# Centring first and scaling behind the products: one transformer block on eight cores

## The chip, the cores and the metric

The kernel runs on all eight NeuronCores of one Trainium2 chip. Each core takes 256 of the 2048 tokens and computes the whole block for them; the cores exchange nothing, and all of them read the same weights. A time is the device time in microseconds of the slowest core. Engines are TensorE (PE, its weight loads PEld), VectorE (DVE), ScalarE (ACT), GpSimd (POOL) and SyncE (SP), each with an instruction queue of its own that is worked off in order; semaphores tie them together.

## The reference

Tokens have 512 features. The block is a norm, a branch with a series in powers of a gate plus a gated feed-forward layer, a residual sum, a second norm and a linear layer whose weights are stored quantised. Cut to what is computed:

```python
def layernorm(x):                                   # no gain, no offset
    return (x - mean(x)) / sqrt(var(x) + 1e-5)

def branch(h):                                      # h: tokens x 512
    up   = h @ up_w.T                               # 128 wide
    delta = h @ gate_w.T - local_point
    out  = up @ local_approx_output.T
    for m in 1..6:                                  # exp(m*log|delta| - disc[m]) with its sign
        t = delta**m * exp(-disc[m]) * up
        if m > 4: t = t * (abs(delta) <= 2.5)
        out = out + t @ fuse_weight[:, :, m-1].T
    ffn = (silu(h @ ffn_gate_w.T) * (h @ ffn_up_w.T)) @ ffn_down_w.T    # 1248 wide
    return out + ffn

x = x + branch(layernorm(x))                        # x: (4, 512, 512)
w = (qweight - zeros) * scales                      # groups of 32
x = x + layernorm(x) @ w.T + bias
```

## The kernel before, in words

**Tiles and precision.** A core holds its 256 tokens as two tiles of 128 tokens (tile 0 and tile 1) with the features along the free axis. TensorE turns them, so that the features lie on the partitions in four blocks of 128 (`xT`); blocks 0 and 1 are called near, 2 and 3 far. Every product is made in three: each operand is split into a high part (a rounded copy made by ScalarE) and a low part (the rest, made by VectorE as operand minus high part), and high x high, low x high and high x low are summed. That holds for tokens, weights, the gated hidden values and the powers.

**Steps.** The work behind the first norm is a row of eleven steps (`STEPS`). Step s has a pair of weight blocks, gate and up, of 128 columns each, for one chunk of the hidden layer (`chunk_of`); step 2 is the branch (`BRANCH_STEP`), with the up and gate weights of the series; the last two, 9 and 10, share the remainder of the hidden layer, one for each token tile (`TAIL_STEP`, `tail_gate_up`). A full step is 24 products of 256 columns into one PSUM bank, its first half the gate, its second half the up value. Two steps later (`DOWN_LAG`) six down products of 512 columns add the chunk to the sums of the two tiles. Step 0 alone is computed with the tokens as the stationary operand, tile by tile and by near and far blocks (`first_term`, `first_gate_up`), so that it can begin before all has arrived; its result is turned back (`turn_first_h`). Behind the steps come the products of the series (`fuse`), with the turn of the tail's hidden values in between (`turn_tail`), the last down products, the second norm and the linear layer in three parts (`linear`).

**The order on each queue is written out by hand.** SP issues all loads in one order: two tiles of tokens, the four halves of the first two steps' weights, then the pairs and thirds (down weights) in turn, each into a slot that the low part of an earlier weight has set free, then the quantised weights. ScalarE and VectorE run a loop over s, in which `before` is s - 1. On ScalarE (lines 407 to 421) an iteration is: high part of a power, SiLU of step `before`, high part of its third, high part of its h, and high part of the weights of step s + 2. On VectorE (lines 795 to 811) it is: the gated product of step `before` (line 707), a power (734), the low part of a power (746, 748), the low part of the third (687), the low part of h (718), and the low part of the weights of step s + 2 (677). The high part of h on ScalarE waits for the gated product, and the weights of step s + 2 stand behind it on ScalarE's queue. In iterations 10 and 11 VectorE also centres the two halves of the quantised weights.

**The opening.** VectorE takes mean and variance of tile 0, then of tile 1 (`stats`), GpSimd raises variance + eps to the power -1/2 (`inv_std`), and VectorE centres and scales in one pass per part (`first_norm`, line 776): near half of tile 0, far half of tile 0, tile 1. TensorE turns each part (line 442), with products of ones as warm-up in between (line 450); ScalarE copies the high parts out of PSUM (line 316) and splits the weights (lines 324 and 337); the first products (line 476) wait for the high part of tile 0's near half and for the high part of the first weights.

## Time and profile before

| | |
|---|---|
| device time, median of 3 runs | 74.63 us (74.35 to 75.78) |
| the profiled execution | 74.89 us; span of its slowest core, core 2, 73.1 us |
| spans of cores 0 to 7 | 72.0, 72.4, 73.1, 71.9, 72.5, 71.5, 72.4, 72.7 us |
| mean granted TensorE clock | 1.000 on six cores, 0.995 and 0.996 on cores 1 and 7 |
| busy on core 2 | PE 67.9 us (93%), DVE 55.6 (76%), ACT 36.1 (49%), POOL 7.6 (10%) |
| share of the chain that ended last | PE 84%, DMA 9%, others 1% or less each |
| median from issue to landing | a pair of weights (512 KB) 11.4 us, tokens 3.5 us |

The span runs from a core's first instruction to its last; the device time of the same execution is 1.8 us longer. Busy shares are averages over the span. The chain is followed back from the last instruction: at each step to what released it, or to the instruction before it on its engine. Times in the views are microseconds from the start of the span.

### The profile page before, as it was taken

To read this page: it belongs to the slowest core of one execution; us is meant where nothing else is said; L and a number is where in the kernel's file an instruction comes from. 1 tells how busy PE (TensorE), PEld (TensorE's weight loads), DVE (VectorE), ACT (ScalarE), POOL (GpSimd) and SP (SyncE) were. 2 spreads that over 40 slices of the span, in tenths; PEclk is the share of its full clock that TensorE was granted. 3 is DMA by queue.
4 is the path that set the end of the run, shared out by engine and by line. 5 is a ranking of instruction groups with operands and counts; after the bars stand their busy time and mean duration, and the time that the engine had idled before them with its cause. 6 is when DMAs were issued, how large, how long until landed. Compare 5 with 4: busy or idle time off the path is not lost.

```text
span 73.1 us, 1157 instructions; the slowest of 8 cores (71.5 to 73.1 us)
## 1 busy us (share of the span) xinstructions
PE 67.9 (93%) x415; PEld 58.2 (80%) x415; DVE 55.6 (76%) x105; ACT 36.1 (49%) x68; POOL 7.6 (10%) x17
## 2 busy tenths in 40 slices
PE   4995599999999999999999999999999999999950
PEld 1323389999898999899999989898888888888940
DVE  1078479787786999999979769699899996378730
ACT  6201495847719797967649195817324702004000
POOL 4024001900000000000000000000000001803600
PEclk9999999999999999999999999999999999999999
DMA  0869999999999999999999972000000000000052
GB/s 0 212 159 250 316 285 291 314 327 305 289 364 313 339 346 317 279 334 341 349 305 316 243 175 76 1 0 0 0 0 9 0 0 0 0 0 0 0 215 72
DMA packets 5189, 13.05 MB, mean 179 GB/s; under 512 B 576, under 2 KB 832, under 8 KB 5056
## 3 DMA queue, kind: packets, MB, share of 16 engines
q1 hardware_dynamic: 5184, 12.98, 57.6%
q8 instruction: 3, 0.05, 0.3%
q14 instruction: 2, 0.02, 0.1%
HBM read 12.46 MB, written 0.52 MB: 178 GB/s over the span
## 4 chain that ended last, share of the span: by engine, by line
PE 84%; DMA 9%; SPq 1%; DVE 1%; ACT 1%; issue 0%
PE sum_bank L435 32%; PE gu_bank L457 31%; DMA gu_raw<-first 9%; PE gu_bank L595 8%; PE gu_bank L542 7%; PE gu_bank L476 3%; PE sum_bank L476 2%; SPq L266 1%; PE turn_bank L442 1%; DVE out_sb L825 1%; PE turn_bank L520 1%; ACT gu_w L324 1%; PE gu_bank L442 0%; PE turn_bank L512 0%
## 5 line engine op out<-in xcount | busy, mean ns | idle before, releaser
L457 PE MATMUL gu_bank<-xT_hi,gu_w 128*128 128x256 f32 x128 | 18.7, 280 | 0.0
L457 PEld LDWEIGHTS gu_bank<-xT_hi,gu_w 128*128 128x128 f32 x128 | 16.9, 188 | 0.4
L435 PE MATMUL sum_bank<-down_w,hT 128*128 128x512 f32 x60 | 15.4, 392 | 0.0
L435 PEld LDWEIGHTS sum_bank<-down_w,hT 128*128 128x128 f32 x60 | 10.8, 188 | 1.9
L677 DVE TENSOR_TENSOR gu_w<-gu_raw,gu_w 128x1024 fp32r<-128x1024 f32 (+1 forms) x9 | 10.7, 1191 | 1.8 <-ACT gu_w L337 1.8
L435 PE MATMUL sum_bank<-fuse_w,rT 128*128 128x512 f32 x42 | 10.4, 395 | 0.0
L457 PE MATMUL gu_bank<-xT_lo,gu_w 128*128 128x256 f32 x64 | 10.0, 279 | 0.0
L337 ACT ACTIVATE gu_w<-gu_raw 128x1024 fp32r<-128x1024 f32 (+1 forms) x9 | 9.2, 1024 | 0.0
L435 PEld LDWEIGHTS sum_bank<-fuse_w,rT 128*128 128x128 f32 x42 | 7.7, 188 | 1.5
L457 PEld LDWEIGHTS gu_bank<-xT_lo,gu_w 128*128 128x128 f32 x64 | 8.6, 188 | 0.0
L316 ACT ACTIVATE xT_hi<-turn_bank 128x256 fp32r<-128x256 f32 (+1 forms) x4 | 2.0, 488 | 12.9 <-PE turn_bank L442 12.9
L292 POOL TENSOR_TENSOR rstd<-var_eps,minus_half 128x1 f32<-128x1 f32 x4 | 2.3, 570 | 54.8 <-DVE var_eps L646 54.8
L687 DVE TENSOR_TENSOR down_w<-third_raw,down_w 128x512 fp32r<-128x512 f32 x10 | 6.9, 685 | 0.1
L450 PE MATMUL gu_bank<-warm 128*128 128x512 bf16 (+1 forms) x15 | 5.3, 507 | 1.2 <-DVE warm L779 1.0
L364 ACT ACTIVATE silu_gate<-gu_bank 128x256 f32<-128x256 f32 (+1 forms) x9 | 3.3, 370 | 6.2 <-PE gu_bank L542 3.2
L348 ACT ACTIVATE down_w<-third_raw 128x512 fp32r<-128x512 f32 x10 | 6.2, 623 | 0.0
L450 PEld LDWEIGHTS gu_bank<-warm 128*128 128x128 bf16 x15 | 1.7, 122 | 4.3 <-issue 2.0
L642 DVE BATCH_NORM_STATS2 bn<-X 128x6 f32<-128x512 f32 x4 | 2.8, 690 | 3.0 <-DMA X<-x 3.0
L379 ACT ACTIVATE hT<-h 128x256 fp32r<-128x256 f32 x7 | 2.9, 419 | 3.1 <-DVE h L707 3.1
L595 PE MATMUL gu_bank<-q_split,xT_hi 128*128 128x256 f32 (+1 forms) x24 | 4.3, 321 | 0.0
L542 PE MATMUL gu_bank<-gu_w,xT_hi 128*128 128x448 f32 x16 | 4.2, 364 | 0.0
L707 DVE TENSOR_TENSOR h<-gu_bank,silu_gate 128x256 f32<-128x256 f32 x7 | 2.9, 419 | 1.5 <-ACT silu_gate L364 1.5
(78 smaller groups left out, 89.0 us busy)
## 6 DMA issues: line engine op xcount, KB each, us to landing
gu_raw<-pairs SPq DMA_DIRECT2D x9, 512.0 KB, 11.4
third_raw<-thirds SPq DMA_DIRECT2D x11, 256.0 KB, 11.2
gu_raw<-first SPq DMA_DIRECT2D x4, 256.0 KB, 7.1
q_val<-q_w SPq DMA_DIRECT2D x1, 1024.0 KB, 11.0
gu_raw<-tail SPq DMA_DIRECT2D x2, 448.0 KB, 12.7
gu_raw<-branch SPq DMA_DIRECT2D x1, 515.5 KB, 9.0
X<-x SPq DMA_DIRECT2D x2, 256.0 KB, 3.5
q_zero<-q_zeros SPq DMA_DIRECT2D x1, 256.0 KB, 11.8
```

Of the source, the lines that this page charges most:

```text
L337: act.activation(dst, gu_raw[:, i % GU_RAW_SLOTS, 0:w], ACT.Copy).then_inc(gu_hi, 1)
L348: act.activation(dst, third_raw[:, s % THIRD_RAW_SLOTS, :], ACT.Copy).then_inc(third_hi, 1)
L364: act.activation(silu_gate[:, f % 2, 0:w], gu_bank[s % GU_BANKS][:, 0:w], ACT.Silu) \
L379: act.activation(hT[:, f % H_SLOTS, 0, :], src, ACT.Copy).then_inc(h_hi, 1)
L435: mm = pe.matmul(ps, a, b, start=(first and j == 0), stop=(last and j == len(pairs) - 1))
L450: pe.matmul(gu_bank[1][:, 0:columns].rearrange("p (j n) -> p j n", j=times), warm[:, :], warm[:, :].unsqueeze(1).to_broadcast([P, times, P ...
L457: mm = pe.matmul(gu_bank[s % GU_BANKS][:, half * T:(half + 1) * T], gu_w[:, s % GU_SLOTS, part, col:col + P], xT[:, k, :], start=(first an ...
L476: mm = pe.matmul(first_bank[i][:, 0:2 * P], xT[:, k, token_tile(i)], gu_w[:, 0, part, 2 * k * P:2 * (k + 1) * P], start=(first and k == ks ...
L542: mm = pe.matmul(gu_bank[(TAIL_STEP + i) % GU_BANKS][:, 0:TAIL_COLUMNS], xT[:, n * (K // 2) + j, token_tile(i)], gu_w[:, step % GU_SLOTS, ...
L595: mm = pe.matmul(gu_bank[n][:, 0:w], xT[:, k, token_tile(i)], q_split[:, part, k, c:c + w], start=(t == 0 and k == 0), stop=(t == 2 and k ...
L677: dve.tensor_tensor(lo, gu_raw[:, i % GU_RAW_SLOTS, 0:w], hi.bitcast(F32), ALU.subtract) \
L687: dve.tensor_tensor(lo, third_raw[:, s % THIRD_RAW_SLOTS, :], hi.bitcast(F32), ALU.subtract) \
```

## The change

The first norm no longer scales the tokens. Each part is centred in one pass without rstd, in the order near half of tile 0, near half of tile 1, far half of tile 1, far half of tile 0; the first three of the turns are near tile 0, all of tile 1, far tile 0, and the last of them is moved into the first step's products. The factor rstd is applied where a nonlinear function needs it: to the gate values before SiLU, and to the branch's gate before delta; what is left of it (one factor per token) is applied to the final sums. In step 0 and in the tail, where tokens lie on the partitions, it is the scale operand of SiLU. In the other steps, where tokens lie along the free axis, a row of rstd on all partitions is needed: TensorE turns a broadcast of it (`turn_row`), ScalarE copies it out (`copy_row`), and VectorE multiplies the gate half by it (`scaled_gate`) ahead of SiLU. In the loops the gated product moves behind the third on VectorE, and SiLU behind the third on ScalarE. Step 0's products start with the low part of the tokens.

```diff
-WARM_START, WARM_STATS, WARM_SCALE, WARM_NORM, WARM_TURN = 7, 2, 2, 1, 3
+WARM_START, WARM_STATS, WARM_CENTRE, WARM_TURN, WARM_WEIGHTS = 7, 2, 1, 3, 1
...
-        FIRST = [(0, 0, K // 2, turn_bank[0]), (0, K // 2, K // 2, gu_bank[2]), (1, 0, K, turn_bank[1])]
+        FIRST = [(0, 0, K // 2, turn_bank[0]), (1, 0, K, turn_bank[1]), (0, K // 2, K // 2, gu_bank[2])]
+        CENTRE_PARTS = [(0, 0, K // 2), (1, 0, K // 2), (1, K // 2, K // 2), (0, K // 2, K // 2)]
+        TURN_AFTER = [1, 3, 4]
...
             def first_silu():
-                act.wait_ge(first_tile_done, 1)
-                act.activation(silu_gate[:, 0, token_tile(0)], first_bank[0][:, 0:P], ACT.Silu) \
-                    .then_inc(first_silu_done, 1)
+                act.wait_ge(rstd_ready, TILES)
+                act.wait_ge(second_tile_done, 1)
+                act.activation(silu_gate[:, 0, token_tile(1)], first_bank[1][:, 0:P], ACT.Silu,
+                               scale=rstd[:, 1:2]).then_inc(first_silu_done, 1)
...
+            def copy_row():
+                act.wait_ge(row_turned, 1)
+                act.activation(rstd_row[:, :], turn_bank[1][:, 0:T], ACT.Copy).then_inc(row_ready, 1)
...
             def silu(s):
                 f = chunk_of(s)
-                act.wait_ge(gu_done, s + 1)
...
+                else:
+                    act.wait_ge(gate_ready, f)
+                    act.activation(silu_gate[:, f % 2, :], gate[:, f % 2, :], ACT.Silu).then_inc(silu_done, 1)
...
             split_turned(0, 1)
+            half_gu_hi(0, 1)
             split_turned(0, 2)
-            half_gu_hi(0, 1)
             for half in range(2):
                 half_gu_hi(1, half)
             first_silu()
+            copy_row()
             for s in range(STEPS + 1):
                 before = s - 1
                 for m in SPLITS_AT.get(s, []):
                     split_power(m)
+                if before >= 0:
+                    split_third(before)
                 if before == BRANCH_STEP:
-                    act.wait_ge(delta_ready, 1)
+                    act.wait_ge(branch_gate_ready, 1)
...
                 elif before > 0:
                     silu(before)
-                if before >= 0:
-                    split_third(before)
                 if 0 <= before < TAIL_STEP and before != BRANCH_STEP:
                     split_h(chunk_of(before))
                 if s + 2 < PAIRS:
...
                 pe.wait_ge(mean_ready, 1)
-                warm_up(WARM_SCALE)
-                pe.wait_ge(rstd_ready, 1)
-                warm_up(WARM_NORM)
+                warm_up(WARM_CENTRE)
                 turn(0, 0)
+                warm_up(WARM_TURN)
                 turn(0, 1)
-                warm_up(WARM_TURN, WARM_COLUMNS // 2)
-                turn(0, 2)
+                warm_up(WARM_WEIGHTS)
...
-                pe.wait_ge(xT_hi_ready[0][0], 1)
+                pe.wait_ge(xT_lo_ready[0], 1)
                 for k in near:
                     pe.wait_ge(gu_hi, k + 1)
-                    first_term(0, [k], 0, xT_hi, first=k == 0)
-                pe.wait_ge(xT_lo_ready[0], 1)
-                first_term(0, near, 0, xT_lo)
+                    first_term(0, [k], 0, xT_lo, first=k == 0)
+                first_term(0, near, 0, xT_hi)
+                turn(0, 2)
+                pe.wait_ge(xT_hi_ready[0][1], 1)
+                first_term(1, near, 0, xT_hi, first=True)
...
+            def turn_row():
+                pe.wait_ge(rstd_ready, TILES)
+                for i in range(TILES):
+                    mm = pe.transpose(turn_bank[1][:, token_tile(i)], rstd[:, i:i + 1].to_broadcast([P, P]),
+                                      ident[:, :])
+                mm.then_inc(row_turned, 1)
...
             first_gate_up()
+            turn_row()
             gate_up(1)
...
+            def scaled_gate(s):
+                f = chunk_of(s)
+                dve.wait_ge(gu_done, s + 1)
+                if f >= 2:
+                    dve.wait_ge(silu_done, f - 1)
+                dve.tensor_tensor(gate[:, f % 2, :], gu_bank[s % GU_BANKS][:, 0:T], rstd_row[:, :], ALU.mult) \
+                    .then_inc(gate_ready, 1)
...
             def branch_delta():
                 dve.wait_ge(gu_done, BRANCH_STEP + 1)
+                dve.tensor_tensor(branch_gate[:, :], gu_bank[BRANCH_STEP % GU_BANKS][:, T:2 * T], rstd_row[:, :],
+                                  ALU.mult).then_inc(branch_gate_ready, 1)
...
-            def first_norm(p):
-                i, k, ks, _ = FIRST[p]
-                dve.wait_ge(rstd_ready, i + 1)
+            def centre(p):
+                i, k, ks = CENTRE_PARTS[p]
                 cols = slice(k * P, (k + ks) * P)
-                dve.tensor_scalar(xhat[:, i, cols], X[:, i, cols], mean_var[:, i, 0:1], rstd[:, i:i + 1],
-                                  ALU.subtract, ALU.mult).then_inc(xhat_ready[0], 1)
+                dve.tensor_scalar(xhat[:, i, cols], X[:, i, cols], mean_var[:, i, 0:1], None, ALU.subtract) \
+                    .then_inc(xhat_ready[0], 1)
...
-            for i in range(TILES):
-                dve.wait_ge(x_loaded[i], 16)
-                stats(i, i)
-            for p in range(len(FIRST)):
-                first_norm(p)
+            dve.wait_ge(x_loaded[0], 16)
+            mean_and_var(0, 0)
+            centre(0)
+            add_eps(0)
+            dve.wait_ge(x_loaded[1], 16)
+            mean_and_var(1, 1)
+            centre(1)
+            centre(2)
+            add_eps(1)
             split_turned(0, 0)
+            centre(3)
...
             first_gated()
+            dve.wait_ge(row_ready, 1)
             for s in range(STEPS + 1):
                 before = s - 1
                 if before == BRANCH_STEP:
                     branch_delta()
-                elif before > 0:
-                    gated(before)
+                elif 0 < before < TAIL_STEP:
+                    scaled_gate(before)
 
                 for m in POWERS_AT.get(s, []):
                     next_power(m)
...
                 if before >= 0:
                     split_third(before)
+                if before > 0 and before != BRANCH_STEP:
+                    gated(before)
                 if 0 <= before < TAIL_STEP and before != BRANCH_STEP:
                     split_h(chunk_of(before))
...
-                dve.scalar_tensor_tensor(out=X[:, i, :], in0=sum_bank[i][:, :], scalar=1.0, in1=X[:, i, :],
+                dve.scalar_tensor_tensor(out=X[:, i, :], in0=sum_bank[i][:, :], scalar=rstd[:, i:i + 1], in1=X[:, i, :],
```

## Rows read from the trace of the kernel before

**Rows 1.** The page, busy time of each engine, with its share and instructions.
```profile
PE 67.9 (93%) x415; PEld 58.2 (80%) x415; DVE 55.6 (76%) x105; ACT 36.1 (49%) x68; POOL 7.6 (10%) x17
```
**Rows 2.** The chain that ended last, core 2: start us, us, what.
```profile
1.63 6.79 DMA gu_raw<-first
...
9.01 1.09 PE gu_bank L476 x6
...
12.57 2.81 PE gu_bank L457 x24
...
37.95 1.39 PE sum_bank L435 x6
...
43.53 2.43 PE gu_bank L542 x12
...
52.48 0.44 PE turn_bank L520 x4
...
61.14 0.44 PE turn_bank L442 x4
```
**Rows 3.** Timeline of VectorE, core 2: start, us, line, out<-in, [idle before <-releaser].
```profile
18.14 0.42 DVE L707 TENSOR_TENSOR h<-gu_bank,silu_gate 128x256 f32<-128x256 f32 x1
...
19.99 1.22 DVE L677 TENSOR_TENSOR gu_w<-gu_raw,gu_w 128x1024 fp32r<-128x1024 f32 x1 [0.50 <-ACT gu_w L337]
21.13 0.48 DVE L724 TENSOR_SCALAR delta<-gu_bank,lp 128x256 f32<-128x256 f32 x1
...
28.06 0.42 DVE L707 TENSOR_TENSOR h<-gu_bank,silu_gate 128x256 f32<-128x256 f32 x1
28.39 0.41 DVE L734 TENSOR_TENSOR power<-power,delta 128x256 f32<-128x256 f32 x1
28.72 0.48 DVE L748 SCALAR_TENSOR_TENSOR rT<-power,coef,rT 128x256 fp32r<-128x256 f32 x1
29.12 0.68 DVE L687 TENSOR_TENSOR down_w<-third_raw,down_w 128x512 fp32r<-128x512 f32 x1
29.72 0.41 DVE L718 TENSOR_TENSOR hT<-h,hT 128x256 fp32r<-128x256 f32 x1
30.06 1.22 DVE L677 TENSOR_TENSOR gu_w<-gu_raw,gu_w 128x1024 fp32r<-128x1024 f32 x1
31.19 0.42 DVE L707 TENSOR_TENSOR h<-gu_bank,silu_gate 128x256 f32<-128x256 f32 x1
31.53 0.41 DVE L734 TENSOR_TENSOR power<-power,delta 128x256 f32<-128x256 f32 x1
...
32.39 0.48 DVE L748 SCALAR_TENSOR_TENSOR rT<-power,coef,rT 128x256 fp32r<-128x256 f32 x1
...
40.40 1.09 DVE L677 TENSOR_TENSOR gu_w<-gu_raw,gu_w 128x896 fp32r<-128x896 f32 x1
...
51.65 1.22 DVE L677 TENSOR_TENSOR fuse_w<-gu_raw,fuse_w 128x1024 fp32r<-128x1024 f32 x1 [0.26 <-ACT fuse_w L337]
...
59.22 0.68 DVE L832 SCALAR_TENSOR_TENSOR X<-sum_bank,X 128x512 f32<-128x512 f32 x1
...
60.14 0.49 DVE L843 TENSOR_SCALAR xhat<-X,x_mean 128x512 f32<-128x512 f32 x1
```
**Rows 4.** Timeline of ScalarE, core 2, ahead of the weights that VectorE waits for.
```profile
18.59 0.42 ACT L379 ACTIVATE hT<-h 128x256 fp32r<-128x256 f32 x1 [0.83 <-DVE h L707]
18.91 1.05 ACT L337 ACTIVATE gu_w<-gu_raw 128x1024 fp32r<-128x1024 f32 x1
```
**Rows 5.** Timeline of TensorE, core 2: the first warm-up products and the first products.
```profile
1.04 4.40 PE L450 MATMUL gu_bank<-warm 128*128 128x512 bf16 x11 [1.04 <-DVE warm L779]
...
9.01 0.60 PE L476 MATMUL gu_bank<-gu_w,xT_hi 128*128 128x256 f32 x2 [0.74 <-ACT gu_w L324]
```
**Rows 6.** Timelines of VectorE and TensorE on core 4, the opening.
```profile
5.58 0.69 DVE L642 BATCH_NORM_STATS2 bn<-X 128x6 f32<-128x512 f32 x1 [0.80 <-DMA X<-x]
...
8.46 0.50 PE L476 MATMUL gu_bank<-gu_w,xT_hi 128*128 128x256 f32 x2
```

More of the change, by code:

```diff
@@ L86, in block_kernel @@
         xhat = sb("xhat", [P, TILES, H], F32)
+        rstd_row = sb("rstd_row", [P, T], F32)
+        gate = sb("gate", [P, 2, T], F32)
+        branch_gate = sb("branch_gate", [P, T], F32)
         xT_hi = sb("xT_hi", [P, K, T], F32R)
@@ L167, in block_kernel @@
         silu_done = sem("silu_done")
-        first_tile_done = sem("first_tile_done")
+        second_tile_done = sem("second_tile_done")
+        row_turned = sem("row_turned")
+        row_ready = sem("row_ready")
+        gate_ready = sem("gate_ready")
+        branch_gate_ready = sem("branch_gate_ready")
         first_silu_done = sem("first_silu_done")
@@ L410, in _ @@
                     split_power(m)
+                if before >= 0:
+                    split_third(before)
                 if before == BRANCH_STEP:
-                    act.wait_ge(delta_ready, 1)
+                    act.wait_ge(branch_gate_ready, 1)
                     act.activation(power[:, 0, :], gu_bank[BRANCH_STEP % GU_BANKS][:, 0:T], ACT.Copy) \
                         .then_inc(up_copied, 1)
+                    act.wait_ge(delta_ready, 1)
                     act.activation(abs_delta[:, :], delta[:, :], ACT.Abs).then_inc(abs_ready, 1)
@@ L439, in turn @@
                 i, k0, ks, bank = (FIRST, SECOND)[n][p]
-                pe.wait_ge(xhat_ready[n], p + 1)
+                pe.wait_ge(xhat_ready[n], p + 1 if n else TURN_AFTER[p])
                 for k in range(ks):
@@ L491, in first_gate_up @@
                     first_term(0, [k], 1, xT_hi)
-                pe.wait_ge(xT_hi_ready[0][2], 1)
-                first_term(1, near, 0, xT_hi, first=True)
                 first_term(1, near, 1, xT_hi)
-                pe.wait_ge(xT_hi_ready[0][1], 1)
                 pe.wait_ge(gu_hi, gu_hi_count(0))
-                first_term(0, far, 0, xT_hi)
                 first_term(1, far, 0, xT_hi)
                 pe.wait_ge(xT_lo_ready[0], 2)
-                first_term(0, far, 0, xT_lo)
+                first_term(1, far, 0, xT_lo)
+                pe.wait_ge(xT_hi_ready[0][2], 1)
+                first_term(0, far, 0, xT_hi)
+                first_term(1, near, 0, xT_lo)
                 pe.wait_ge(first_gu_lo, 1)
-                first_term(0, far, 1, xT_hi, last=True).then_inc(first_tile_done, 1)
-                first_term(1, far, 1, xT_hi)
+                first_term(1, far, 1, xT_hi, last=True).then_inc(second_tile_done, 1)
+                first_term(0, far, 1, xT_hi)
                 pe.wait_ge(xT_lo_ready[0], 3)
-                first_term(1, near, 0, xT_lo)
-                first_term(1, far, 0, xT_lo, last=True).then_inc(gu_done, 1)
+                first_term(0, far, 0, xT_lo, last=True).then_inc(gu_done, 1)
+            def turn_row():
[4 more added lines that the diff above has]
+                mm.then_inc(row_turned, 1)
             def turn_first_h():
@@ L640, in _, with mean_and_var @@
         def _(dve):
-            def stats(n, i):
+            def mean_and_var(n, i):
                 dve.bn_stats(bn[:, n, :], X[:, i, :]).then_inc(bn_ready, 1)
@@ L645, in stats, with add_eps @@
                 dve.wait_ge(mean_ready, n + 1)
+            def add_eps(n):
                 dve.tensor_scalar(var_eps[:, n:n + 1], mean_var[:, n, 1:2], EPS, None, ALU.add) \
@@ L690, in first_gated @@
             def first_gated():
-                for i, silus, ready in ((0, first_silu_done, first_h_ready), (1, silu_done, h_ready)):
+                for i, silus, ready in ((1, first_silu_done, first_h_ready), (0, silu_done, h_ready)):
                     dve.wait_ge(silus, 1)
@@ L722, in branch_delta @@
                 dve.wait_ge(gu_done, BRANCH_STEP + 1)
+                dve.tensor_tensor(branch_gate[:, :], gu_bank[BRANCH_STEP % GU_BANKS][:, T:2 * T], rstd_row[:, :],
+                                  ALU.mult).then_inc(branch_gate_ready, 1)
                 dve.wait_ge(point_copied, 1)
-                dve.tensor_scalar(delta[:, :], gu_bank[BRANCH_STEP % GU_BANKS][:, T:2 * T], lp[:, 0:1], None,
-                                  ALU.subtract).then_inc(delta_ready, 1)
+                dve.wait_ge(branch_gate_ready, 1)
+                dve.tensor_scalar(delta[:, :], branch_gate[:, :], lp[:, 0:1], None, ALU.subtract) \
+                    .then_inc(delta_ready, 1)
                 dve.wait_ge(delta_ready, 1)
@@ L844, in _ @@
                                       ALU.subtract).then_inc(xhat_ready[1], 1)
-                stats(TILES + i, i)
+                mean_and_var(TILES + i, i)
+                add_eps(TILES + i)
                 for p in parts:
```

12 lines of the change are left out of this document (7 added, 5 removed).

## The prediction

> **What bounds the kernel now.** I read the engines' busy shares on the page first: TensorE is busy 67.9 us, 93% of the span [rows 1]. A share is an average, so the chain of waits comes next, in order of time [rows 2]. Its first piece that matters is a load: the first half of the first weights, issued at 1.63, lands 6.79 us later, and ScalarE's split of it lets the first product start at 9.01. From there nearly everything on the chain is TensorE, to its last product. So before 9.01 the load decides, and after it TensorE's own queue does. A full step is 24 products in 2.81 us and six down products in 1.39 us, together 4.20 us.
>
> That says nothing of how close VectorE and ScalarE come behind. For this I read VectorE's timeline through the steps [rows 3] and ScalarE's beside it [rows 4]. The reader is to see two things. First, VectorE runs its seven instructions of a middle step back to back: the gated product at 28.06, the next one at 31.19, 3.13 us a step. It is fast enough, since a step lasts 4.20 us. Second, what happens when nothing covers ScalarE: the gated product at 18.14 is followed on ScalarE by the high part of h (18.59) and the high part of the next weights (18.91, 1.05 us), and only then, at 19.99, after 0.50 us of idling, can VectorE make their low part. From a gated product to the low weights thus takes 1.85 us, whatever VectorE does in between. In the middle steps power, its split, the third and the low part of h fill that time (28.06 to 30.06).
>
> **The opening.** Removed: the waits for rstd ahead of the first centring and turns. On the profiled core, the slowest, this buys nothing: the first product still needs the weights that land at 8.42 and their split, so it stays at 9.01. The first step's 24 products take 3.56 us there (9.01 to 12.57), against 2.81 in a step without waits, so 0.75 of waiting can at most be won by the new order. Added on TensorE's path are two transposes in the middle and two of rstd, 0.11 each by the four at 61.14, together 0.44. The sum lies between −0.31 and +0.44; I take 0, as the second half of the split still follows the first. The third warm-up product at full width and the rest of the warm-up lie ahead of 9.01, covered by the load. The row copy on ScalarE and VectorE's wait for it (0.4 us) are covered too: the high part of h behind them waits for TensorE's turns of h, which follow the second step's products, 2.81 us after 12.57. SP and POOL issue the same work; the last weight load waits for the low part of step 6's weights, which comes at about 30.1 below, and 11.4 us to landing leaves it some 10 us early.
>
> **The steps.** For each of seven chunks VectorE gets one more pass over 256 columns, a PSUM tile times an SBUF tile, which is the form of the gated product: 0.42 us, 0.33 to the next start [rows 3]. The branch step gets one more as well. That the final sums take a [P,1] scalar in place of 1.0 I cost at nothing: the pass over them stands once per tile (59.22).
>
> By count alone this is 8 × 0.33 = 2.6 us on an engine with room for it. The Trainium skill would have it so: its page "VectorE: DVE Perf Modes", section "Rules for kernel authors", says of chained operations "Minimize op *count*, not sems". By that the round would be 3.13 + 0.33 = 3.46, still under 4.20, and nothing would be lost. I make it a rival.
>
> I decide against it by the order. The new loop has, on VectorE: scaled gate, power, split of a power, third, **gated product, low h, low weights**. The gated product has gone behind everything that covered ScalarE's two passes. From its start to the next round's start there are now 1.85 (18.14 to 19.99) and 1.13 (30.06 to 31.19), 2.98 us, with only the low h inside. Ahead of it stand the scaled gate 0.33, power 0.33, split 0.40 and third 0.60 (starts from 28.39 to 29.72). SiLU runs during these. A round is 1.66 + 2.98 = **4.64 us**, and TensorE's step is 4.20. VectorE and ScalarE, each waiting for the other, become the bound.
>
> Round by round, from the start at 18.14, which TensorE still sets: the first 0.33 + 0.60 + 2.98 = 3.91. The branch: scaled 0.45 with its hand-off, delta 0.48 (row at 21.13), then on ScalarE abs 0.32 and the weights 1.05, hand-offs 0.06, low weights 1.13, 3.49. The next has a plain split of 0.33, 4.57. Then 4.64; then one with the kept power, 0.86 instead of 0.33 (31.53 to 32.39), 5.17; two with tail weights of 896 columns, an eighth less of 1.05 + 1.13, 4.37 each; one without a power, 4.31. The sum is 34.83, so the eighth round ends at 52.97. Starts on the way: 34.75, 39.92, 44.29, 48.66.
>
> What is late on TensorE: the down product at 37.95 needs low h at 34.75 + 2.19 + 1.32 = 38.26, 0.3 late. The next one, due at 42.14 (1.39 ahead of 43.53), needs it at 39.92 + 1.66 + 1.32 = 42.90, by then 0.5 more. The first tail product, due at 43.53 and now at 44.3, reads two weight loads; the second one's high part comes at 44.29 + 1.66 + 0.45 + 0.32 + 0.92 = 47.64 where 45.5 was asked, 2.1 more, and its low part adds 0.2. That is 3.1 us. In the rounds before the turn of the tail VectorE still has split 0.40, third 0.60, tail gate 0.33, low weights 1.13, centring of q 1.13, third 0.60 and the last tail gate 0.39, ending at 57.55. TensorE turns the tail at 52.48 now; it will at 57.6 or 57.7, **5.2 late** in all. Last, VectorE's queue to the end: from the low weights at 51.65 to the residual at 59.22 it has 7.57 us of work without gaps; started at 57.55 it reaches the residual at 65.12, 5.9 late, and its centred tokens (60.14, 0.49 long) are ready 0.5 before their turn at 61.14, so TensorE waits 0.2 to 0.3 there. The sum is 5.5 us.
>
> The profiled execution took 74.89 us, its span 73.1 and 1.79 around it; it stands 0.26 over the median of the runs. 74.89 + 5.5 is 80.4, and on the median, 74.63 + 5.5, **80.1 us**.
>
> **Rivals.** (a) *Only the count matters.* If ScalarE's weights came ahead of the gated product, the round would be 3.46 us. For it: the low weights of the last pair stand at 40.40, 3 us before the tail asks for them, so a small lag would be hidden. Against it: ScalarE's queue has the high h, which waits for the gated product, ahead of the weights; a lag of 0.44 a round added to the first 3 us spends that reserve. It decides if a round is under 4.2. The time would be 74.6, and this is the rival on the other side, no change; 8%.
>
> (b) *The stalls cost the clock.* TensorE idles about 2.1 us once and 1.9 us ahead of the tail's turn. The first eleven warm-up products took 4.40 us, 0.40 each [rows 5], where products of the same 512 columns take 0.23 each at 37.95; the profile grants 1.00 there, yet 512 columns in 0.40 is the rate of 1.2 GHz, and the engine had stood idle before. One such spell costs 11 × 0.17 = 1.9 us. After the first stall it would hide under the second; after the second it would not: 82.0. Against it: the 0.74 us of idling before 9.01 left the products behind it at full rate (24 from 12.57 in 2.81 us), and longer pauses the trace does not show. The Trainium skill, "TensorE: Matmul & The Clock Gate", section on the HAM clock gate, holds that the throttled state is the default and activity lifts it; no run here shows a stall of 2 us yet. 14%.
>
> (c) *Rounds between.* If hand-offs overlap more, so that a round is 4.3 instead of 4.64, eight rounds give back 2.7 us: 77.4; 6%.
>
> (d) *The opening gains.* On core 4 the second tile lands at 5.58, the first product starts at 8.46, behind the statistics of both tiles [rows 6]. There the new order gives at most 0.8 us (low tokens at about 7.6). If the slowest core were such a one and (a) held as well, 74.63 − 0.8 + 0.4 = 74.2; faster by 2% needs 1.5 us, which no core has. 2%.
>
> **How the numbers follow.** The forecast has 70%, its own range 78.6 (0.1 less in each of eight hand-offs and 0.7 at the opening) to 81.6. The range over all, 78.4 to 82.4, takes in (b), and leaves out (a), (c) and (d), 16%, and a little at the upper end. Slower by over 2% (about what a measurement of this kernel can tell from no change, 1.5 us) are the forecast, (b) and (c), 90%; within 2%, (a), 8%; faster 2%.
>
> **What would show it.** In the changed trace: VectorE idle for about 0.5 us before low h and 0.7 before low weights in every middle step, released by ScalarE; rounds of 4.6 us between scaled gates; TensorE waiting in the first tail product for ScalarE's weights and before the turn of the tail for VectorE; the first product on the slowest core as late as now. Wrong would be: VectorE back to back through the steps, or gated products that start as soon as TensorE is done, or TensorE at full share from 9 to 70 us.

## The result, and the profile after

The changed kernel takes 80.19 us in the median of six runs (80.05 to 82.27), the kernel before, timed beside it, 75.16 (74.35 to 79.39). Run against run the ratio is 1.076, 95% interval 1.073 to 1.080: slower by 5.7 us on 74.6. In one of the six runs (82.27) two cores were granted 0.84 of the clock on the mean; the ratio is taken from the fast runs of both kernels alone. The profiled execution took 80.28 us, the span of its slowest core, core 7, is 78.5; all eight lie between 77.7 and 78.5.

The page of the changed kernel, core 7: busy time of each engine, the granted clock in 40 slices, the shares of the chain that ended last, and three of the costliest groups (after the second bar: idle time before them, and what ended it).

```profile
PE 71.2 (91%) x416; PEld 59.4 (76%) x416; DVE 58.6 (75%) x114; ACT 37.9 (48%) x69; POOL 7.2 (9%) x17
...
PEclk9999999999999999999999997599999999999999
...
DVE 30%; PE 23%; DMA 14%; issue 12%; ACT 12%; SPq 4%; DVEq 0%; ACTq 0%
...
L705 DVE TENSOR_TENSOR gu_w<-gu_raw,gu_w 128x1024 fp32r<-128x1024 f32 (+1 forms) x9 | 10.8, 1196 | 5.1 <-ACT gu_w L346 5.1
...
L754 DVE TENSOR_TENSOR hT<-h,hT 128x256 fp32r<-128x256 f32 x7 | 3.0, 425 | 3.4 <-ACT hT L397 3.4
```

Against [rows 1] hardly anything has moved: TensorE 91% where it was 93%, VectorE 75% where it was 76%. Whoever reads only busy shares would call this kernel bound by TensorE, as before. The chain says otherwise: TensorE's share is 23% where it was 84%, and VectorE, ScalarE and the gaps between them ("issue") have 54%. The two groups say where: nine low parts of weights waited 5.1 us for ScalarE's high part, and seven low parts of h waited 3.4, or 0.48 each. VectorE is three quarters busy and yet the bound, because its idle time lies inside the loop of hand-offs.

The chain of waits of the changed kernel, core 7 (start, us, what):

```profile
15.53 1.07 ACT gu_w L346
...
16.63 1.23 DVE gu_w L705
17.86 0.33 DVE gate L729
...
29.76 0.42 DVE gate L729
...
31.51 0.35 DVE h L743
...
31.88 0.02 ACT hT L397
...
32.20 1.05 ACT gu_w L346
...
57.00 0.31 DVE h_tail L736
...
57.45 0.63 PE turn_bank L545 x4
...
66.30 0.66 PE turn_bank L462 x4
```

From 15.5 to 57.4 no piece of it is TensorE's. One round on VectorE's timeline, with its neighbours (start, us, line, [idle before <-releaser]):

```profile
17.77 0.42 DVE L729 TENSOR_TENSOR gate<-gu_bank,rstd_row 128x256 f32<-128x256 f32 x1
...
29.76 0.42 DVE L729 TENSOR_TENSOR gate<-gu_bank,rstd_row 128x256 f32<-128x256 f32 x1
30.09 0.42 DVE L773 TENSOR_TENSOR power<-power,delta 128x256 f32<-128x256 f32 x1
30.43 0.48 DVE L787 SCALAR_TENSOR_TENSOR rT<-power,coef,rT 128x256 fp32r<-128x256 f32 x1
30.82 0.68 DVE L715 TENSOR_TENSOR down_w<-third_raw,down_w 128x512 fp32r<-128x512 f32 x1
31.42 0.42 DVE L743 TENSOR_TENSOR h<-gu_bank,silu_gate 128x256 f32<-128x256 f32 x1
32.33 0.43 DVE L754 TENSOR_TENSOR hT<-h,hT 128x256 fp32r<-128x256 f32 x1 [0.48 <-ACT hT L397]
33.27 1.23 DVE L705 TENSOR_TENSOR gu_w<-gu_raw,gu_w 128x1024 fp32r<-128x1024 f32 x1 [0.52 <-ACT gu_w L346]
34.41 0.42 DVE L729 TENSOR_TENSOR gate<-gu_bank,rstd_row 128x256 f32<-128x256 f32 x1
...
56.92 0.39 DVE L736 TENSOR_TENSOR h_tail<-gu_bank,silu_gate 128x224 f32<-128x224 f32 x1
...
64.78 0.75 DVE L878 SCALAR_TENSOR_TENSOR X<-sum_bank,rstd,X 128x512 f32<-128x512 f32 x1
...
65.75 0.49 DVE L889 TENSOR_SCALAR xhat<-X,x_mean 128x512 f32<-128x512 f32 x1
```

From one scaled gate to the next are 4.65 us (29.76 to 34.41), where [rows 3] had 3.13. The five instructions up to the gated product follow each other; behind it VectorE waits twice, since ScalarE's two passes are then all that is left to wait for: the high part of h from 31.88 and, behind it on the same queue, the high part of the next weights from 32.20. In [rows 3] the same two passes of [rows 4] had power, split and third beside them.

TensorE's timeline of core 7, its waits from the middle steps to the turn of the tail and, last, the turn of the tokens; then the same two places of waiting on core 6:

```profile
38.00 1.66 PE L455 MATMUL sum_bank<-down_w,hT 128*128 128x512 f32 x6 [0.52 <-DVE hT L754]
...
42.65 1.66 PE L455 MATMUL sum_bank<-down_w,hT 128*128 128x512 f32 x6 [0.19 <-DVE hT L754]
44.15 0.57 PE L567 MATMUL gu_bank<-gu_w,xT_hi 128*128 128x448 f32 x2
...
47.44 0.72 PE L567 MATMUL gu_bank<-gu_w,xT_hi 128*128 128x448 f32 x2 [1.92 <-ACT gu_w L346]
47.97 0.95 PE L567 MATMUL gu_bank<-gu_w,xT_lo 128*128 128x448 f32 x2
...
49.48 2.41 PE L455 MATMUL sum_bank<-down_w,hT 128*128 128x512 f32 x6
...
57.45 0.63 PE L545 MATMUL turn_bank<-ident,h_tail 128*128 128x128 f32 x4 [0.41 <-DVE h_tail L736]
...
62.70 3.56 PE L455 MATMUL sum_bank<-fuse_w,rT 128*128 128x512 f32 x15
66.30 0.66 PE L462 MATMUL turn_bank<-ident,xhat 128*128 128x128 f32 x4
```
```profile
46.84 0.68 PE L567 MATMUL gu_bank<-gu_w,xT_hi 128*128 128x448 f32 x2 [1.93 <-ACT gu_w L346]
...
56.85 0.63 PE L545 MATMUL turn_bank<-ident,h_tail 128*128 128x128 f32 x4 [1.67 <-DVE h_tail L736]
```

The weight loads (PEld) for the turn of the tokens, core 2 before and core 7 after:

```profile
60.75 0.58 PEld L442 LDWEIGHTS turn_bank<-ident,xhat 128*128 128x128 f32 x4
```
```profile
66.29 0.42 PEld L462 LDWEIGHTS turn_bank<-ident,xhat 128*128 128x128 f32 x4 [0.45 <-DVE xhat L889]
```

TensorE waits 1.9 us inside the first tail product, for the second half of weights that ScalarE and VectorE are late with, and again before the turn of the tail. On core 6 the second wait is 1.67; on core 7 0.41, because there TensorE ran slower for a while behind the first (more on that at the end). It makes no difference: from the first scaled gate to the turn of the tail are 39.68 us on core 7 (17.77 to 57.45) and 39.69 on core 6 (17.16 to 56.85). VectorE's and ScalarE's sum sets that distance. In the kernel before TensorE set it: 18.14 to 52.48, 34.34 us. The difference on core 7 is 5.34 us. The two spans lie 5.4 apart: the rounds start 0.37 us earlier in this execution (17.77), and 0.43 more pass between the turn of the tail and the end.

### The profile page after: what moved, and what is told of

It is laid out like the page before. It is cut to its first block, busy times and chain, and to the rows that moved or that the text cites. A ratio compares the mean times of both kernels' runs of the same rounds, so it can differ in the third digit from the quotient of the medians.

```text
span 78.5 us, 1176 instructions; the slowest of 8 cores (77.7 to 78.5 us)
## 1 busy us (share of the span) xinstructions
PE 71.2 (91%) x416; PEld 59.4 (76%) x416; DVE 58.6 (75%) x114; ACT 37.9 (48%) x69; POOL 7.2 (9%) x17
## 4 chain that ended last, share of the span: by engine, by line
DVE 30%; PE 23%; DMA 14%; issue 12%; ACT 12%; SPq 4%; DVEq 0%; ACTq 0%
DMA gu_raw<-pairs 14%; PE sum_bank L455 14%; ACT gu_w L346 10%; PE gu_bank L620 7%; DVE down_w L715 7%; DVE gate L729 4%; DVE gu_w L705 3%; DVE rT L787 3%; DVE h L743 3%; DVE fuse_w L705 3%; DVE power L773 2%; DVE q_val L796 1%; ACT fuse_w L346 1%; PE turn_bank L462 1%; SPq L278 1%
## 5 line engine op out<-in xcount | busy, mean ns | idle before, releaser
L455 PE MATMUL sum_bank<-down_w,hT 128*128 128x512 f32 x60 | 16.5, 413 | 0.7 <-DVE hT L754 0.7
L455 PEld LDWEIGHTS sum_bank<-down_w,hT 128*128 128x128 f32 x60 | 11.6, 201 | 3.3 <-DVE hT L754 1.1
L470 PE MATMUL gu_bank<-warm 128*128 128x512 bf16 x14 | 6.3, 599 | 1.0 <-DVE warm L817 1.0
L567 PE MATMUL gu_bank<-gu_w,xT_hi 128*128 128x448 f32 x16 | 4.9, 402 | 1.9 <-ACT gu_w L346 1.9
L383 ACT ACTIVATE silu_gate<-gate 128x256 f32<-128x256 f32 x7 | 2.9, 418 | 5.5 <-DVE gate L729 5.5
L754 DVE TENSOR_TENSOR hT<-h,hT 128x256 fp32r<-128x256 f32 x7 | 3.0, 425 | 3.4 <-ACT hT L397 3.4
L567 PEld LDWEIGHTS gu_bank<-gu_w,xT_hi 128*128 128x128 f32 x16 | 3.0, 203 | 2.9 <-ACT gu_w L346 2.3
```

What stands on the lines that cost most here:

```text
L383: act.activation(silu_gate[:, f % 2, :], gate[:, f % 2, :], ACT.Silu).then_inc(silu_done, 1)
L455: mm = pe.matmul(ps, a, b, start=(first and j == 0), stop=(last and j == len(pairs) - 1))
L470: pe.matmul(gu_bank[1][:, 0:columns].rearrange("p (j n) -> p j n", j=times), warm[:, :], warm[:, :].unsqueeze(1).to_broadcast([P, times, P ...
L567: mm = pe.matmul(gu_bank[(TAIL_STEP + i) % GU_BANKS][:, 0:TAIL_COLUMNS], xT[:, n * (K // 2) + j, token_tile(i)], gu_w[:, step % GU_SLOTS, ...
L754: dve.tensor_tensor(hT[:, f % H_SLOTS, 1, :], src, hT[:, f % H_SLOTS, 0, :].bitcast(F32), ALU.subtract).then_inc(h_lo, 1)
```

## The experiments

Theory: the loops lose the time, by the order (ScalarE's two passes laid open behind the gated product) and by the added passes together, and the opening is worth about nothing. Rivals: the added passes alone do it; the order alone does it; the new opening does it, through the clock.

### One part at a time

`e1_weights_ahead`, against the changed kernel: ScalarE makes the weights ahead of the high part of h.
```diff
+                if before >= 1 and s + 2 < PAIRS:
+                    split_gu(s + 2)
                 if 0 <= before < TAIL_STEP and before != BRANCH_STEP:
                     split_h(chunk_of(before))
-                if s + 2 < PAIRS:
+                if before < 1 and s + 2 < PAIRS:
                     split_gu(s + 2)
```


> The changed kernel with one thing moved: from iteration 2 on, ScalarE makes the high part of the next weights ahead of the high part of h instead of behind it. All added passes stay. Order theory: ScalarE's 1.05 us for the weights then run beside power, third and gated product, a round of VectorE falls from 4.64 us to about 4.0, under TensorE's 4.2, the waits of TensorE in the tail go, and the time is that of the kernel before, 74.3 to 75.0 us. Count theory (the eight added passes on VectorE are what costs): nothing is taken from VectorE's work, so the time stays near 80. If ScalarE's order mattered only in part, 76 to 78.

`e2_product_back`, against the changed kernel: gated product and SiLU go back to where they were in the loops; the added passes stay.
```diff
-                if before >= 0:
-                    split_third(before)
...
                 elif before > 0:
                     silu(before)
+                if before >= 0:
+                    split_third(before)
...
                 for m in POWERS_AT.get(s, []):
                     next_power(m)
+                if before > 0 and before != BRANCH_STEP:
+                    gated(before)
...
-                if before > 0 and before != BRANCH_STEP:
-                    gated(before)
```


> The changed kernel with the gated product put back ahead of the low part of the power and of the third on VectorE (right behind the power), and SiLU ahead of the third on ScalarE; the eight added passes and the whole opening stay. Order theory: power split, third and low h cover ScalarE's two passes again, a round is about 3.9 us (0.9 until SiLU is back, then 3.0), under 4.2, and the time is 74.3 to 75.0 us. Count theory: VectorE does as much as in the changed kernel, so about 80. If SiLU's new wait for the scaled gate is what costs, more than 80, since the product now waits for it.

`e3_order_alone`, against the kernel before: only the order of the two loops is the new one; no pass is added.
```diff
                     split_power(m)
+                if before >= 0:
+                    split_third(before)
...
-                if before >= 0:
-                    split_third(before)
...
-                elif before > 0:
-                    gated(before)
...
                     split_third(before)
+                if before > 0 and before != BRANCH_STEP:
+                    gated(before)
```


> The kernel before, with its opening and its norm, and only the order of the two loops taken from the change: gated product behind the third on VectorE, SiLU behind the third on ScalarE. No pass is added. Order theory: rounds of 4.31 us with a power in them (3.33 ahead of and in the exposed stretch less the scaled gate's 0.33), 4.84 in the one with the kept power; summed from 18.14 as in the prediction this turns the tail 2.6 us late and adds 0.3 at the end: 77.5 us. Count theory: no pass is added, so 74.6 us, no change.

`e4_opening_alone`, against the changed kernel: the loops of the kernel before; the gates of the steps and the branch's gate are left without their factor rstd.
```diff
-                    act.wait_ge(gate_ready, f)
-                    act.activation(silu_gate[:, f % 2, :], gate[:, f % 2, :], ACT.Silu).then_inc(silu_done, 1)
+                    act.wait_ge(gu_done, s + 1)
+                    act.activation(silu_gate[:, f % 2, :], gu_bank[s % GU_BANKS][:, 0:T], ACT.Silu) \
+                        .then_inc(silu_done, 1)
...
-                elif 0 < before < TAIL_STEP:
-                    scaled_gate(before)
+                elif before > 0:
+                    gated(before)
```


> The changed kernel's opening, first step, turned row, its copy and the scaled final sums, with the loops of the kernel before; the row's factor is left out of the gates of seven chunks and of the branch, so that no scaled gate stands in the loops. Prediction: the opening is worth nothing on the slowest core (bounds -0.3 to +0.4), 74.6 us. If centring before rstd starts the first products earlier on the slowest core too, 73.9 to 74.3. If the transposes in the middle and of the row are not covered, 75.0.

Measured, all on one chip: the kernel before 77.59 us; e1 77.74; e2 77.88, ratio 1.007 (1.003 to 1.011); e3 77.75, 1.002 (0.999 to 1.006); e4 77.40, 0.997 (0.992 to 1.002). The profiles answer why even the order alone, which was to lose 2.9 us, lost nothing. The chain of waits of e2, its slowest core:

```profile
33.29 3.20 PE gu_bank L477 x24
...
38.06 3.20 PE gu_bank L477 x24
```

On this chip TensorE was granted 0.81 of its clock in the middle of all four profiled kernels, for 15 to 33 us; the kernel before was not profiled here, but its cores have means of 0.90 to 0.96, as theirs have (0.91 to 0.96). 24 products take 3.20 us, a step 4.77 (33.29 to 38.06) instead of 4.20. The rounds on VectorE came out as the orders say, 4.33 us for e3, some 4.0 for e1 and e2, and all of them hide under 4.77. So this set shows the rounds and says nothing of what they cost at full clock: as a test of the time it is inconclusive, and I repeated its main runs on other chips. e2 is not among them, so what the gated product's place alone gives back at full clock is not shown.

### The same at full clock

The second set has the changed kernel again (`c1_change_again`), e1 again (`c2_weights_ahead`), e3 again (`c3_order_alone`), and a new one, `e5_load_order`: e1, and SP issues the first weights' half between the two token tiles.
```diff
-            for i in range(TILES):
+            def load_x(i):
...
+            load_x(0)
...
+                if i == 0:
+                    load_x(1)
```


> The changed kernel once more, beside the others on one chip. On the chip of the first four experiments TensorE was granted 0.81 of its clock from about 15 to 45 us, so that a step of the kernel before takes 4.78 us instead of 4.20. Order theory: the changed kernel goes by VectorE's and ScalarE's rounds (4.65 us), which that clock does not touch: 79.8 to 80.4 us, where the kernel before takes 77.6, a ratio near 1.03; with the full clock again 80.2 over 74.6 to 75.2, a ratio of 1.07 to 1.08. Count theory (the loss is a share of the work added on a busy engine) expects the same 1.07 to 1.08 on both, so 83 us there.

> The changed kernel with ScalarE's weights ahead of its high part of h (the first experiment), beside the changed kernel on one chip. Order theory: as the kernel before within 0.4 us, whatever the clock, since its rounds of 4.0 us are under TensorE's step at either. With the full clock 74.3 to 75.0.

> The kernel before with only the loops' order of the change (the third experiment). Its rounds were 4.33 us, between TensorE's step of 4.20 with the full clock and 4.78 with 0.81 of it. Order theory: with the full clock about 77.5 us, 2.9 over the kernel before, ratio 1.03 to 1.04; with 0.81 no change. Count theory: no change in either.

> The first experiment's kernel with one load moved: the first half of the first weights is issued between the two token tiles instead of behind both. If the load of the weights is what holds the first product on the slowest core, it starts up to 0.4 us earlier and the time falls by 0.2 to 0.6 us against the first experiment's kernel. If the second tile's statistics hold it (the low part of the tokens stands behind them on VectorE), the later tile costs as much as the weights win: no change, or 0.2 to 0.4 us slower.

Here the kernel before ran at 74.40 us, all cores at full clock. c3 took 78.02, ratio 1.048 (1.041 to 1.054). The other three came out well above what was expected, 82.08, 81.83 and 83.27, because in them pairs of cores were granted only 0.81 from about 13 us to the end, and such a core takes 79 to 82 us. So I compare the spans of cores whose mean clock is 0.97 or more, over all runs (medians, us; a reading is one core in one run):

| | full clock | readings | over the kernel before |
|---|---|---|---|
| kernel before | 72.0 | 88 | |
| c3, order alone | 75.25 | 48 | 3.25 |
| c2, added passes, ScalarE's weights ahead | 73.8 | 20 | 1.8 |
| c1, the change | 77.5 | 40 | 5.5 |
| e5 | 75.6 | 33 | 3.6 |

The rival that the passes alone do it falls with c3: without one added pass the order loses 3.25 us. That the order alone does it falls with c1 against c3: the passes inside that order, with the new opening, cost 2.25 more. And one move on ScalarE's queue, c2 against c1, gives back 3.7 of the 5.5. c3 on core 1, a round of VectorE and TensorE's two waits:

```profile
23.61 0.42 DVE L734 TENSOR_TENSOR power<-power,delta 128x256 f32<-128x256 f32 x1
...
25.79 0.43 DVE L718 TENSOR_TENSOR hT<-h,hT 128x256 fp32r<-128x256 f32 x1 [0.48 <-ACT hT L379]
26.74 1.23 DVE L677 TENSOR_TENSOR gu_w<-gu_raw,gu_w 128x1024 fp32r<-128x1024 f32 x1 [0.53 <-ACT gu_w L337]
27.88 0.42 DVE L734 TENSOR_TENSOR power<-power,delta 128x256 f32<-128x256 f32 x1
```
```profile
44.26 0.68 PE L542 MATMUL gu_bank<-gu_w,xT_hi 128*128 128x448 f32 x2 [0.98 <-ACT gu_w L337]
...
53.95 0.63 PE L520 MATMUL turn_bank<-ident,h_tail 128*128 128x128 f32 x4 [1.35 <-DVE h_tail L700]
```

The same two gaps of 0.48 and 0.53 stand in the round, now 4.27 us (one of 3.13 in the kernel before), and the same two places of TensorE wait, for less.

c2 was to cost nearly nothing, since its round is under TensorE's step, and cost 1.8 us. Its core 7, VectorE and then TensorE:

```profile
16.80 0.42 DVE L731 TENSOR_TENSOR gate<-gu_bank,rstd_row 128x256 f32<-128x256 f32 x1
...
27.88 0.42 DVE L731 TENSOR_TENSOR gate<-gu_bank,rstd_row 128x256 f32<-128x256 f32 x1
...
30.45 0.43 DVE L756 TENSOR_TENSOR hT<-h,hT 128x256 fp32r<-128x256 f32 x1 [0.48 <-ACT hT L397]
30.79 1.22 DVE L707 TENSOR_TENSOR gu_w<-gu_raw,gu_w 128x1024 fp32r<-128x1024 f32 x1
31.93 0.42 DVE L731 TENSOR_TENSOR gate<-gu_bank,rstd_row 128x256 f32<-128x256 f32 x1
```
```profile
44.47 0.67 PE L569 MATMUL gu_bank<-gu_w,xT_hi 128*128 128x448 f32 x2 [0.25 <-DVE gu_w L707]
...
52.74 0.63 PE L547 MATMUL turn_bank<-ident,h_tail 128*128 128x128 f32 x4 [1.06 <-DVE h_tail L738]
```

The weights' gap is gone, the one before the low h is not, and the round is 4.05 (27.88 to 31.93), under 4.20. Yet from the first scaled gate to the turn of the tail are 35.94 us (16.80 to 52.74) where TensorE alone needs 34.34. The rounds hold in the middle, but towards the end the work is cut otherwise: a tail step is 12 products of 448 columns and six down products, 3.8 us on TensorE (44.97 to 48.80 in c2), while VectorE has the first half of the quantised weights to centre besides, as before, 1.13 us ahead of the last tail gate. A round under the step is not enough; the sum from the first hand-over to the turn has to fit. The 1.6 between the two distances is nearly all of the 1.8; that the short steps and the centring make it is read from the trace, and no run takes them out. That is a miss of my expectation, and of a condition in the prediction.

e5 brought a loss where at most 0.4 us was expected: its full-clock cores are slower than c2's, 75.6 against 73.8 (13 of the 33 lost the clock for a spell, at means of 0.98 or less; the other 20 have 75.05). An earlier first half of the weights doesn't help, since the second token tile, whose turns stand ahead of the first products on TensorE's queue, now lands later: its statistics start at 6.5 to 7.3 over the cores (4.9 to 5.7 in c2), and the first scaled gate at 18.1 or later (16.7 to 17.7).

### Opening and loops apart

`o1_opening_alone` is e4 again. `o4_opening_less_warm` is the same with less warm-up. `o2_loops_alone` has the opening and the norm of the kernel before and the loops of the change, so that the factor rstd is applied a second time in the gates and the sums. `c4_change_third` is the change once more. First the line of o4 against o1, then an excerpt of o2 against the changed kernel:
```diff
-WARM_START, WARM_STATS, WARM_CENTRE, WARM_TURN, WARM_WEIGHTS = 7, 2, 1, 3, 1
+WARM_START, WARM_STATS, WARM_CENTRE, WARM_TURN, WARM_WEIGHTS = 7, 2, 1, 1, 0
```
```diff
-        FIRST = [(0, 0, K // 2, turn_bank[0]), (1, 0, K, turn_bank[1]), (0, K // 2, K // 2, gu_bank[2])]
+        FIRST = [(0, 0, K // 2, turn_bank[0]), (0, K // 2, K // 2, gu_bank[2]), (1, 0, K, turn_bank[1])]
...
-                dve.tensor_scalar(xhat[:, i, cols], X[:, i, cols], mean_var[:, i, 0:1], None, ALU.subtract) \
-                    .then_inc(xhat_ready[0], 1)
+                dve.tensor_scalar(xhat[:, i, cols], X[:, i, cols], mean_var[:, i, 0:1], rstd[:, i:i + 1],
+                                  ALU.subtract, ALU.mult).then_inc(xhat_ready[0], 1)
```


> The opening of the change with the loops of the kernel before (the kernel of the fourth experiment; the row's factor is left out of the steps' gates). On the last chip some pairs of cores were granted 0.81 of TensorE's clock from about 13 us to the end, in each of the kernels with the new opening, never in the kernel before or in the one with only its loops' order changed. If the new opening brings that on (where the chip does it at all), some pairs here take 78 to 80 us of span and the time is 80 to 82 us; the other cores stay within 0.5 us of the kernel before. If the added passes in the loops bring it on, no core is granted less, and the time is that of the kernel before or 0.2 to 0.4 less.

> The same kernel as the opening alone, with one warm-up product of ones between the turns instead of three and none behind them. If the denser warm-up ahead of the first products brings on the reduced clock, no pair of cores shows it here and the time is that of the kernel before within 0.4 us; if it is only the start of the products at one instant on all cores, it shows as in the opening alone. If TensorE goes cold without those products, the first step's products take longer on all cores, up to 1.5 us.

> The kernel before with its own opening and norm, and all of the change's loops: order, row, eight scaled passes (the factor is applied a second time behind the products). Order theory: VectorE's rounds are the 4.65 us of the changed kernel, so TensorE turns the tail 5.2 us late: on cores with the full clock a span 5.3 to 5.8 over the kernel before, time 79.6 to 80.4. If part of the loss came from the opening, less than 5. If the new opening alone brings on the reduced clock, no pair of cores at 0.84 here.

> The changed kernel beside its two halves. Order theory: cores with the full clock have spans of 77 to 78.5 us, as the kernel with the loops alone within 0.4 us less, and cores with 0.84 of it 79.5 to 80.5.

On this chip the kernel before had pairs of cores at 0.81 as well (60 of 88 readings), so the times hardly differ: 81.94 before, o1 81.74, o4 81.92, o2 82.59, c4 82.15. By cores:

| | full clock | readings | at 0.84 to 0.85 on the mean | readings |
|---|---|---|---|---|
| kernel before | 71.9 | 28 | 79.65 | 60 |
| o1, opening alone | 72.05 | 18 | 79.6 | 38 |
| o4, opening, less warm-up | 71.85 | 12 | 79.6 | 36 |
| o2, loops alone | 78.0 | 35 | 80.4 | 28 |
| c4, the change | 77.65 | 16 | 80.0 | 40 |

The opening by itself costs 0.15 us or nothing, and the loops by themselves lose 6.1 at full clock, all that the change loses and 0.35 beyond. That settles the place. The scaled gates of o2 on core 0:

```profile
28.96 0.42 DVE L726 TENSOR_TENSOR gate<-gu_bank,rstd_row 128x256 f32<-128x256 f32 x1
...
33.62 0.42 DVE L726 TENSOR_TENSOR gate<-gu_bank,rstd_row 128x256 f32<-128x256 f32 x1
```

The round is 4.66 with the old opening too. The right half of the table is the counter-proof: where TensorE is slow, its step of 4.77 covers a round of 4.65, and the change loses only 0.35 us. What o1, o2 and o4 were to tell of the clock they could not, as the kernel before showed the same on this chip.

## Why the prediction was right, and where it was not

80.1 us was forecast, 80.19 came, inside both ranges; the ratio puts it at 1.076 where the forecast is 1.073 of 74.63. By its steps:

- **The opening, 0 on the slowest core.** Right in size: o1 and the kernel before lie 0.15 us apart. In the profiled execution the first product again waits for ScalarE's split of the first weights, but not as late as before: 8.42 on core 7, 9.01 on core 2 before, since the split could start 0.6 us sooner (7.86 and 8.45). The first step takes 3.40 us to the start of the next, turn of the row included (8.42 to 11.82); on the same timeline it took 3.40 before (9.01 to 12.41). So it came out even (the 3.56 of the prediction runs to the end of its last product). The chain of the changed kernel starts from the landing of the next weights at 15.5, but ScalarE was busy with the pass before them until 15.54, so the transfer held hardly anything up.
- **The start of the rounds, 18.14.** It is 17.77 on core 7, 0.37 earlier, as the first product was earlier. The sum did not have this.
- **The order, rounds of 4.64.** Right, and the heart of it. The eight rounds from 17.77 are 3.93, 3.46, 4.60, 4.65, 5.20, 4.41, 4.41 and, to the next power's split, 4.32, where 3.91, 3.49, 4.57, 4.64, 5.17, 4.37, 4.37 and 4.31 were forecast. The two idle times, 0.48 and 0.52, stand where 0.5 and 0.7 were put; the low weights start 1.85 us behind the gated product as forecast (31.42 to 33.27), so only the split of that time into pass and idling was off.
- **TensorE's waits.** The down product 0.52 (0.3 forecast), the next one 0.19 more (0.5), the first tail product 1.92 (2.1 and 0.2), the turn of the tail 1.67 on core 6 (1.9). All in place; from the start of the rounds to the turn it is 5.34 more where 5.2 was forecast.
- **Before the turn of the tokens, 0.2 to 0.3.** The size came, the cause in part. The turn does wait for VectorE: the centred tokens are ready at 65.75 + 0.49 = 66.24 and the turn starts at 66.30, 0.05 or 0.06 behind them on all eight cores. But TensorE's products end only at 62.70 + 3.56 = 66.26, so it hardly stands still. What is lost is overlap: the weight loads of the turn, which ran ahead under the products in the kernel before, now wait 0.45 us for the tokens. On the chain the turn takes 0.66 where [rows 2] have 0.44. The turn of the tail, also behind a wait, takes 0.63 for 0.44; the sum did not have that.
- **The final sums' [P,1] scalar, nothing.** Missed by little: 0.75 us each instead of 0.68. The first stands ahead of the centred tokens, 0.07; the second is covered, as the chain stays on TensorE from 57.45 to 75.84.
- **The sum.** On core 7 the terms are -0.37 at the start, 5.34 to the turn of the tail and 0.43 behind it, 5.40 in all. 0, 5.2 and 0.3 were forecast. That the small errors nearly cancel is luck; the 5.34 is not.
- **Rival (b), the stalls cost the clock.** It came to pass in part and was hidden. Behind the first stall of 1.9 us the pair of products at 47.97 takes 0.95 where 0.57 is normal and the six down products 2.41 where 1.52 is, with the granted clock falling to 0.5 of full, its 1.2 GHz level, in a slice. Cores 1 and 3 have the same mean clock as core 7, 0.977 to 0.978. The spans of the three, 77.7, 77.9 and 78.5, are no longer than the first scaled gate's start makes them (core 7's is 0.6 later than core 6's, and so is its end): the loss came out of the second wait, as the prediction said it would for this stall. Behind the second wait nothing slowed.
- **Rival (a), only the count matters.** Its condition was wrong. It was to hold if a round came under 4.2. c2 has rounds of 4.05 and loses 1.8 us at full clock. The rule on which it rested, the Trainium skill's "Minimize op *count*, not sems" (page "VectorE: DVE Perf Modes", section "Rules for kernel authors"), would have made c3 free, which adds no operation, and it lost 3.25 us: between two engines that wait on each other, the trace does not agree with it.
- **Rivals (c) and (d), rounds of 4.3 and a gain at the opening.** Neither came: rounds of 4.65, and the opening by itself gained nothing (72.05 against 71.9).

## What to carry to other kernels

When two engines hand work to each other and back inside a loop, lay out one round on paper before moving an instruction: what stands between the hand-over and the return is what hides the other engine, and an instruction moved behind that work costs its whole cover in every round, though no busy share changes. Then add up the rounds from the first hand-over to the last: a round shorter than the bounding engine's step is not enough where the last steps are cut shorter or carry extra work. And a test of such slack is worth only what the bounding engine's clock is on that chip: look at the granted clock ahead of the times.

## What the runs showed of the hardware

**The granted clock of 0.81.** In c4, profiled on core 7:

```profile
PEclk9999999888888888888888888888888888888888
```

From about 14 us to the end the clock is at 0.81, and 24 products take 3.20 us. On the chips of the second and third set it comes by pairs of neighbouring cores (0 and 1, 2 and 3, and so on) in every reading with a mean of 0.84 or 0.85: in the profiled run of c1, cores 0, 1, 4 and 5 have 0.84 on the mean and 79.8 to 80.2 us, cores 2, 3, 6 and 7 0.977 to 1.000 and 77.0 to 78.3. On the chip of the first set all eight cores had it in every reading, for a part of the span (means of 0.90 to 0.96). How often depends on the chip and, on one, on the kernel: on the third chip 60 of 88 readings of the kernel before had it; on the second none of its 88 and none of c3's 48, but 24 of 64 of c1's, 28 of 48 of c2's and 22 of 56 of e5's, which have the new opening and the added passes in common. What brings it on stays open. Less warm-up did not take it away (o4, 36 of 48). The Trainium skill ("TensorE: Matmul & The Clock Gate", Part 1, the HAM clock gate) knows a limiter that takes a whole die to 13/16 once three of its cores run dense products. 13/16 is the 0.81 of these rows; that it takes the whole die they do not bear out, since one pair of a die often had it and the other not, and in c3 and the kernel before on the second chip four busy cores of a die went without.

**A stall of 1.9 us that halves the clock on some cores.** After the same wait, 1.92 us on core 7 and 1.93 on core 6, the one core ran the next products at about half rate and the other at full rate. Which cores it hits changes from run to run: in this one a mean clock of 0.977 or 0.978 stands at cores 1, 3 and 7, in another at 0, 3, 5, 6 and 7. Where no later wait hides it, it costs time: in the profiled run of c3, core 0 alone waited 1.89 us for the first weights (the others 0.35 or less), had a granted clock of 0.52 over the next 3.5 us, with pairs of 256 columns at 0.63 us instead of 0.40, and a span of 78.3 us where the others have 74.9 to 75.7. How much of that is the clock and how much the late weights no run tells apart.
